# State-space block: the high part of the input written by ScalarE, and the root mean square applied after the output projection

### Which function is being tuned?

```python
x = x + 0.5 * ffn(layernorm(x), wqkv, ...)     # two attention + gated FFN layers
x = x + ssm(layernorm(x), ...)                 # the state-space block
x = x + 0.5 * ffn(layernorm(x), wqkv, ...)

def ssm(x, ln_w, ln_b, W_in, dt_bias, A_log, D, rms_w, W_out):   # 8 heads of 64, state 32
    h = (x - mu) * rsqrt(var + 1e-06) * ln_w + ln_b
    zxbcdt = h @ W_in
    z  = zxbcdt[..., :512]
    xs = silu(zxbcdt[..., 512:1024])
    Bc, Cc = rope(silu(...)), rope(silu(...))
    dt = softplus(zxbcdt[..., -8:] + dt_bias)
    A = -exp(A_log)
    Xc = xh * dt[..., None];  a = dt * A
    M = scores[:, None] * exp(segsum(a))
    Yd = einsum('bhcls,bcshp->bclhp', M, Xc)
    ...                                        # the state passed from chunk to chunk, Yo
    y = (Yd + Yo) + xh * D[None, None, :, None]
    y = y * silu(z)
    y = y * rsqrt(mean(y * y, -1) + 1e-06) * rms_w
    return x + y @ W_out
```

### What was edited?

ScalarE now reads the transposed input twice out of PSUM: once into the high part and once into the full one, and VectorE only subtracts. y is transposed and projected without its division by the root mean square; the factor is multiplied onto the projected output where the residual is added. As x2h is twice silu(x), dt was halved before the product, and D too; neither is now, so y is twice as large at that step and the term under the root is four times as large. The initial counts of the semaphores are shared by five engines, and the matmuls of the first bias and three splits of weights stand elsewhere in the order.

```diff
@@
 EPS_SSM = 1e-6
 LOG1P_TERMS = 8
 
-DTB, NEGA, DHALF = 0, NH, 2 * NH
+DTB, NEGA, DSKIP = 0, NH, 2 * NH
 LNW = 3 * NH
 LNBM = LNW + KT
 RMSW = LNBM + KT
@@
         xc, xcd = V[:, 2, :], V[:, 3, :]
         x2h, z2h = by_cos[:, 0], by_cos[:, 1]
         ysum, dx = by_sin[:, 0], by_sin[:, 1]
-        y2, yn = qk[:, 0], qk[:, 1]
+        y2 = qk[:, 0]
         ysq = o_sb
         oT_f = o_sb[:].rearrange("p h d -> p (h d)")
         bcT = qT[:].rearrange("p c t -> p (c t)")[0:D_STATE, 0:2 * P]
@@
         tbc = pT_flat[:, 1, 2 * P:2 * P + 64]
         bc2 = pT_flat[:, 1, 2 * P + 64:2 * P + 128]
         tiny = pT_flat[:, 1, 3 * P:4 * P]
-        (v_, av_, e_, d_, r_, s_, s2_, p_, dt_, dth_, a_) = [tiny[:, k * NH:(k + 1) * NH] for k in range(11)]
+        (v_, av_, e_, d_, r_, s_, s2_, p_, dt_, a_) = [tiny[:, k * NH:(k + 1) * NH] for k in range(10)]
         ex = [probs_flat[:, 0, k * 3 * NH:(k + 1) * 3 * NH] for k in range(2)]
         ssum, rms, rmsh = [tiny[:, 14 * NH + k:14 * NH + k + 1] for k in range(3)]
         s_tmp = probs_flat[0:D_STATE, 1]
@@
             m_par m_par_done m_loaded m_tab m_stats m_mv m_var m_rstd m_xln m_hn m_xsum
             m_hT_psum m_hTf m_hT_hi m_hT m_b_proj m_x_proj m_z_proj m_tbc m_bmul m_bc m_v m_abs m_e m_dchain m_a
             m_tx m_tz m_x2h m_z2h m_atri m_bcT_psum m_bcT m_misc m_ex m_scT m_d m_L m_yo m_t1 m_MT m_xc m_xcd m_dx
-            m_yd m_upd m_t2 m_t3 m_y2 m_sq m_rv m_rms m_yn m_stmp m_state m_yT_psum m_yT_hi m_yT m_mo m_out m_out_stored
+            m_yd m_upd m_t2 m_t3 m_y2 m_sq m_rv m_rms m_stmp m_state m_yT_psum m_yT_hi m_yT m_mo m_out m_out_stored
             m_u0""".split()
         S = {}
         for nme in names:
@@
         x_in, x_out = t["x_in"], t["x_out"]
         U = t["u_dram"]
 
+        late = [nme for nme in names if nme.startswith("m_")][:15]
+        early = [nme for nme in names if nme not in late]
+
         def start_counts(engine, part):
 
-            for nme in names[part::4]:
+            for nme in early[part::9] + (early[part + 4::9] if part < 4 else []):
                 engine.sem_inc(S[nme], START)
             engine.sem_inc(started, 1)
-            engine.wait_ge(started, 4)
+            engine.wait_ge(started, 5)
 
         def rows(T, row, count=P):
             return T[bass.ds(row, count), :]
@@
                 sp.dma_start(w_out_raw[:], t["w_out"].rearrange("(k p) n -> p k n", p=P)).then_inc(S["m_par"], 16)
                 for dst, name in ((tri, "tri"), (after, "after"), (ones, "ones")):
                     sp.dma_start(dst, t[name]).then_inc(S["m_par"], 16)
-                for o, name in ((DTB, "dt_bias"), (NEGA, "A_log"), (DHALF, "D")):
+                for o, name in ((DTB, "dt_bias"), (NEGA, "A_log"), (DSKIP, "D")):
                     sp.dma_start(small[:, o:o + NH], t[name].rearrange("(a n) -> a n", a=1).to_broadcast([P, NH])).then_inc(S["m_par"], 16)
                 with nc.allow_non_contiguous_dma("parameters laid along partitions, once"):
                     for o, n, name in ((LNW, KT, "m_ln_w"), (LNBM, KT, "m_ln_b"), (RMSW, OT, "rms_w")):
@@
 
             def stack(b):
 
-                if b == 0:
-                    bias_rows(0)
                 pe.wait_ge(S["wqkv_ready"], START + 2 * b + 1)
                 x = 65 * b
                 if b:
@@
                     ins.then_inc(S["m_d"], 1)
 
                 def transpose_y(m):
-                    pe.wait_ge(S["m_yn"], START + m + 1)
+                    pe.wait_ge(S["m_y2"], START + m + 1)
                     for c in range(OT):
                         ins = nc.tensor.transpose(TP[0][:, c * P:(c + 1) * P],
-                                                  yn[:, 2 * c:2 * c + 2, :].rearrange("p h d -> p (h d)"), ident[:])
+                                                  y2[:, 2 * c:2 * c + 2, :].rearrange("p h d -> p (h d)"), ident[:])
                     ins.then_inc(S["m_yT_psum"], 1)
 
                 def out_project(m):
@@
                             transpose_y(m)
                             out_project(m)
 
+            if 0 in blocks:
+                pe.wait_ge(S["const_done"], START + 1)
+                bias_rows(0)
             pe.wait_ge(S["const_done"], START + 3)
             for b in blocks:
                 stack(b)
@@
 
                 def h_out(x):
                     act.wait_ge(S["m_hT_psum"], START + x + 1)
-                    for k in range(KT):
-                        ins = A(mhf[:, k, 0:P], SC[0][:, k * P:(k + 1) * P], ACT.Identity,
-                                bias=small[:, LNBM + k:LNBM + k + 1], scale=small[:, LNW + k:LNW + k + 1])
-                    ins.then_inc(S["m_hTf"], 1)
+                    for dst, done in ((mh[0], "m_hT_hi"), (mhf, "m_hTf")):
+                        for k in range(KT):
+                            ins = A(dst[:, k, 0:P], SC[0][:, k * P:(k + 1) * P], ACT.Identity,
+                                    bias=small[:, LNBM + k:LNBM + k + 1], scale=small[:, LNW + k:LNW + k + 1])
+                        ins.then_inc(S[done], 1)
 
                 def gates_bcdt(x):
 
@@
         @block.vector
         def _(dve):
             V_ = nc.vector
-            dve.wait_ge(started, 4)
+            start_counts(dve, 8)
 
             def split_lo(raw, pair, hi_done, n, done):
                 dve.wait_ge(S[hi_done], START + n)
@@
                         ins.then_inc(S["ln_done"], 1)
 
             def stack(b):
-                if b == 0:
-                    bias_out(0)
                 V_.tensor_copy(small[:], small_raw[:, 0, :]).then_inc(S["small_done"], 1)
                 lo_qkv(2 * b + 1)
-                lo_o(2 * b + 1)
-                lo_1(2 * b + 1)
-                lo_2(2 * b + 1)
                 xT_low(66 * b)
                 sum_squares(65 * b, 1)
                 rope_products(65 * b, 0, 1, "mulk")
@@
                 V_.memset(kT[:, :, QW - 1, :], 0.0)
                 V_.memset(mask_first[:, P:2 * P], MASKED)
                 kT_out(65 * b, 0)
+                lo_o(2 * b + 1)
+                lo_1(2 * b + 1)
+                lo_2(2 * b + 1)
+                if b == 0:
+                    bias_out(0)
+                    V_.tensor_copy(small[:, B1A:SMALL], small_raw[:, 0, B1A:SMALL])
                 for j in range(QW):
                     step(b, 0, j, False)
                 if b == 0:
@@
 
                 def h_split(x):
                     dve.wait_ge(S["m_hTf"], START + x + 1)
-                    V_.tensor_copy(mh[0][:, :, 0:P], mhf[:, :, 0:P]).then_inc(S["m_hT_hi"], 1)
-                    dve.wait_ge(S["m_hT_hi"], START + x + 1)
                     T(mh[1][:, :, 0:P], mhf[:, :, 0:P], mh[0][:, :, 0:P].bitcast(F32), ALU.subtract).then_inc(S["m_hT"], 1)
 
-                STEPS = LOG1P_TERMS + 8
+                STEPS = LOG1P_TERMS + 7
 
                 def gates_bcdt(x, slot, tabs):
 
@@
                     chain(V_.scalar_tensor_tensor(p_, p_, 1.0, s_, ALU.add, ALU.mult), c + LOG1P_TERMS + 5)
                     chain(V_.tensor_scalar(d_, v_, 0.0, None, ALU.max), c + LOG1P_TERMS + 6)
                     chain(V_.scalar_tensor_tensor(dt_, p_, 2.0, d_, ALU.mult, ALU.add), c + LOG1P_TERMS + 7)
-                    chain(V_.tensor_scalar(dth_, dt_, 0.5, None, ALU.mult), c + LOG1P_TERMS + 8)
                     T(a_, dt_, mp[:, NEGA:NEGA + NH], ALU.mult).then_inc(S["m_a"], 1)
 
                 def gate_x(x):
@@
                                             ALU.add, ALU.mult).then_inc(S["m_x2h"], 1)
                     dve.wait_ge(S["m_x2h"], START + x + 1)
                     dve.wait_ge(S["m_xcd"], START + x)
-                    T(xc.rearrange("p (h d) -> p h d", h=NH), x2h, heads(dth_), ALU.mult).then_inc(S["m_xc"], 1)
+                    T(xc.rearrange("p (h d) -> p h d", h=NH), x2h, heads(dt_), ALU.mult).then_inc(S["m_xc"], 1)
 
                 def gate_z(x):
                     dve.wait_ge(S["m_y2"], START + x)
@@
                     V_.scalar_tensor_tensor(z2h.rearrange("p h d -> p (h d)"), sq[:, 0:INNER], 1.0, QK[:, 0:INNER],
                                             ALU.add, ALU.mult).then_inc(S["m_z2h"], 1)
 
-                def y_norm(m):
-                    dve.wait_ge(S["m_rms"], START + m + 1)
-                    V_.tensor_scalar(yn, y2, rmsh, None, ALU.mult).then_inc(S["m_yn"], 1)
-
                 def yT_low(m):
                     dve.wait_ge(S["m_yT_hi"], START + m + 1)
                     T(oT[1][:].rearrange("p c t -> p (c t)"), TP[0][:], oT[0][:].rearrange("p c t -> p (c t)").bitcast(F32),
@@
 
                 def output(m, j):
                     dve.wait_ge(S["m_mo"], START + m + 1)
-                    T(xsum[:, j, :], TP[0][:, 0:DIM], xsum[:, j, :], ALU.add).then_inc(S["m_out"], 1)
+                    dve.wait_ge(S["m_rms"], START + m + 1)
+                    V_.scalar_tensor_tensor(xsum[:, j, :], TP[0][:, 0:DIM], rmsh, xsum[:, j, :], ALU.mult, ALU.add).then_inc(S["m_out"], 1)
 
                 def bcT_out(x):
```

(10 more changed lines are left out.)

### Where does the old version spend its time?

The page is one execution under the profiler, slowest core; times in us unless marked ns, Lnnn a source line. Parts: engine busy times, 40 slices in busy tenths (PEclk is TensorE's granted clock), DMA queues, the critical chain, the costliest instruction groups (busy, mean ns, idle before and its releaser), DMA issues.

```text
span 3493.7 us, 75295 instructions
## 1 busy us (share of the span) xinstructions
PE 3058.5 (88%) x22910; PEld 2610.3 (75%) x22910; DVE 2553.4 (73%) x7737; ACT 2161.8 (62%) x5127; POOL 1903.1 (54%) x1954
## 2 busy tenths in 40 slices
PE   1899999999999998477878776999999889999998
PEld 1688888888888888355555545888888778888887
DVE  3677777777777776588888886777777776777775
ACT  1577878777877776222222225777777777777775
POOL 1466666655566665244444444655665555555655
PEclk9999999999999999788888888999999999999999
DMA  5111111111111111100000003011111110111111
GB/s 178 63 35 37 39 33 33 43 33 33 33 36 33 42 37 42 41 20 20 21 20 20 20 27 126 28 34 35 41 34 37 33 34 30 37 33 37 37 33 43
DMA packets 177056, 138.96 MB, mean 40 GB/s; under 512 B 27411, under 2 KB 173606, under 8 KB 176934
## 3 DMA queue, kind: packets, MB, share of 16 engines
q1 hardware_dynamic: 170544, 136.95, 12.6%
q10 hardware_dynamic: 6390, 0.81, 0.2%
HBM read 83.17 MB, written 46.14 MB: 37 GB/s over the span
## 4 chain that ended last, share of the span: by engine, by line
PE 51%; DVE 19%; issue 12%; ACT 12%; POOL 3%; DMA 2%; SPq 1%; DVEq 0%; ACTq 0%; POOLq 0%; PEldq 0%
PE SC L473 10%; PE TP L473 10%; PE QK L473 9%; ACT probs L937 5%; PE OB L641 4%; PE VB L473 3%; PE OB L473 3%; DVE by_sin L1153 2%; DVE sq_sums L1165 2%; PE SC L609 2%; PE SC L617 2%; PE TP L609 2%; PE TP L617 2%; PE VB L493 2%; PE QK L493 2%
## 5 line engine op out<-in xcount | busy, mean ns | idle before, releaser
L937 ACT ACTIVATE probs<-probs,neg_maxima 128x256 f32<-128x256 f32 x1024 | 506.8, 497 | 88.2 <-DVE neg_maxima L1236 86.9
L1677 POOL TENSOR_TENSOR gg_lo<-gf,gg_hi 128x256 fp32r<-128x256 f32 x320 | 235.4, 736 | 337.2 <-ACT gg_hi L924 337.2
L473 PE MATMUL SC<-hT_hi,w_hi 128*128 128x256 f32 x1024 | 297.5, 291 | 27.9 <-DVE hT_lo L1203 27.9
L473 PE MATMUL SC<-hT_hi,w_lo 128*128 128x256 f32 x1024 | 286.8, 280 | 0.0
L473 PE MATMUL SC<-hT_lo,w_hi 128*128 128x256 f32 x1024 | 286.6, 280 | 0.0
L1211 DVE SCALAR_TENSOR_TENSOR gf<-SC,small,gl 128x256 f32<-128x256 f32 x256 | 117.7, 478 | 230.0 <-ACT gl L917 230.0
L641 PE MATMUL OB<-pT,V 128*64 128x128 f32 x4096 | 253.2, 277 | 25.9 <-ACT pT L944 25.9
L1643 POOL TENSOR_TENSOR inv_norm<-sq_sums_clipped,halfpow 128x8 f32<-128x8 f32 x130 | 213.1, 1640 | 101.7 <-DVE sq_sums_clipped L1168 98.9
L641 PEld LDWEIGHTS OB<-pT,V 128*64 128x64 f32 x4096 | 222.3, 137 | 50.1 <-ACT pT L944 42.1
L917 ACT ACTIVATE gl<-SC,small 128x256 f32<-128x256 f32 x256 | 121.5, 475 | 197.5 <-PE SC L473 196.8
L473 PEld LDWEIGHTS SC<-hT_hi,w_hi 128*128 128x128 f32 x1024 | 193.7, 189 | 41.7 <-issue 34.7
(11 more groups left out here) (271 smaller groups left out, 11190.8 us busy)
## 6 DMA issues: line engine op xcount, KB each, us to landing
u_in<-u_dram SPq DMA_DIRECT2D x136, 128.0 KB, 2.1
u_dram<-x SPq DMA_DIRECT2D x64, 256.0 KB, 2.1
u_shift<-u_dram SPq DMA_DIRECT2D x136, 64.0 KB, 2.3
rope_raw<-in_rope SPq DMA_DIRECT2D x136, 64.0 KB, 2.1
xres<-in_x SPq DMA_DIRECT2D x32, 256.0 KB, 2.7
mid<-xres SPq DMA_DIRECT2D x32, 256.0 KB, 2.2
xres<-mid SPq DMA_DIRECT2D x32, 256.0 KB, 2.7
out<-xres SPq DMA_DIRECT2D x32, 256.0 KB, 2.1
```

The lines of the kernel that those rows point to most:

```text
L473: ins = nc.tensor.matmul(out, left[a], right[c], start=(first and n == 0), stop=(last and n == 2))
L937: ins = nc.scalar.activation(probs[:, hp, hh, :], probs[:, hp, hh, :], ACT.Exp, bias=neg_maxima[:, h:h + 1], scale=-1.0, accum_out=rowsum[ ...
L1677: G.tensor_tensor(gg[1][:, c, :], gf[:, c % 2, :], gg[0][:, c, :].bitcast(F32), ALU.subtract).then_inc(S["gg_ready"], 1)
```

### How long did it take before?

| what | before |
|---|---|
| time, median of 3 | 3498.74 us (3497.84 to 3500.71) |
| the profiled execution, and its span | 3495.53 us, 3493.7 us |
| busy over the span: PE, DVE, ACT, POOL | 3058.5, 2553.4, 2161.8, 1903.1 us |
| 90 to 1400 us (first attention and FFN stage): PE, DVE busy | 1254.25, 969.98 us |
| 1440 to 2040 us (state space): PE, DVE busy | 471.90, 503.65 us |
| first 90 us: PE, DVE busy | 10.21, 37.13 us |

### What was expected?

VectorE was taken to set the pace in the state-space stage, busy 503.65 us of 600. From 3498.7 us, 77 us there and 12 us at the start were subtracted, giving 3410 us, range 3365 to 3452 us.

### What happened to the run time?

The edit saved 3.0% of the run time.

The changed kernel takes 3392.28 us (median of four, 3392.05 to 3398.07), beside 3498.29 us for the kernel before on the same chip (median of four). The ratio is 0.9700, with a 95% interval of 0.9683 to 0.9717: 106 us less. The profiled execution spans 3390.4 us, beside 3493.7 us, so the two traces hold 103.3 us of it.

What follows compares the result with a forecast made beforehand.

Steps and rivals of the forecast that it cites:

- The state-space stage: Per chunk, VectorE sheds 3.03 us of cast, normalisation and idle time; 2.4 us comes through, 77 us in all.
- the worth of the cast: State-space stage: the cast to the high part leaves VectorE, 1.74 us a chunk, mostly waiting that may partly pass on.
- The normalisation: State-space stage: normalising y leaves VectorE, 0.86 us plus 0.43 us idle a chunk; TensorE's transposes, losing 76.7 us, start earlier.
- ScalarE has room: State-space stage: ScalarE takes two more activations of 0.465 us a chunk, 0.93 us, and has room for them.
- The strongest way to a slower kernel: State-space stage: cast's wait moves to neighbours, ScalarE's 0.93 us delays every chunk; adds 30 us, 3517 us; slower: 0.04.
- The start: Before the first projection: bias matmuls, for which VectorE idled 9.73 us, run during input normalisation; with postponed splits, 12 us.
- the step that the postponed splits overlap waits: At the start: splits put behind the first projection, 1.48 and 3.47 us and a third, overlap waits in part.

### Why was the prediction right in its sum and wrong in its terms?

The forecast was 3410 us, from 77 us in the state-space stage and 12 us at the start. The kernel took 3392.28 us, inside the range of 3365 to 3452 us. That it came so near is luck, as the terms show. The two traces split the 103.3 us between them into 7.7 up to the stage, 35.6 in it and 60.0 behind it.

**The main cause of the measured outcome was not in the forecast.** It held no term for the second attention and FFN sweep, in which nothing is computed otherwise, and so took for granted that this keeps its time. That step failed, by the largest piece of all: 14 turns of its loop went from 1179.8 to 1120.4 us. In the kernel before, VectorE fetched 70 packets of instructions in these turns, and stood still for 38.0 and 22.9 us at two places near the loop's head. After, it fetched none there. The change does this by where VectorE's loop lies in its program: 14 instructions later. Four runs show that the place is the cause, and not the work. The kernel before with 16 idle increments ahead of the sweep took 3440.34 us. The kernel before with only the initial counts done as in the change took 3440.19 us. The kernel after with only these counts put back took 3458.70 us, with 70 packets in the sweep again and the state-space loop fetching as well. And the kernel before with only the factor moved behind the output projection, which takes work away but leaves the loop in its place, fetches the same 70 packets. The page of the profile of the kernel before had a sign of it, which the prediction passed over (27 packets after):

```profile
q14 instruction: 97, 0.79, 0.1%
```

The Trainium skill, in "Runtime: NRT & Kernel Launch", section "Instruction fetch mechanics", says that instructions are held in a small buffer of two blocks that is filled in sequence, and that a taken branch to a target outside it waits for a fetch. The trace agrees in this: the stall of 2.66 us stands right behind the branch back to the head of VectorE's loop, with a packet fetched in it, and the next, of 1.56 us, follows 0.5 us later. The packets of this queue are of 8192 bytes in the trace, where the page speaks of blocks of 16 KiB. No run here measured how large a loop may be or where it must start.

**The state-space stage: right in kind, too large in size.** The forecast was that 2.4 of 3.03 us a chunk come through, 77 us. Measured were 35.6 us, 1.1 us a chunk. The step that failed is the worth of the cast. It was said that some of its waiting may pass to the next operation, and 0.6 us a chunk was taken off in all; it was most of it: the cast was put at 1.74 us a chunk and is worth 0.24. VectorE lost 55.9 us of casts and 27.9 us of normalisations, and got back 27.7 us in the subtraction that follows, 13.7 in the product of x and dt, and 5.9 in the normalisation of the input; its busy time fell by 34.6 us. With the cast alone put back on VectorE the stage took 7.6 us more, and not the 56 us that 32 casts of 1.74 us make: its 46.7 us came back, but the subtraction gave up 30.3. The 5.9 us in the normalisation of the input are not the cast's; they are there when only the factor is moved (20.2 us against 14.4). And the product took 45.1 us even with the cast back, so most of its growth has another reason, which no run isolates. Of the stage's 35.6 us the factor's move, made first, gives 23.9, and the cast's, made last, 7.6; whether the 4.1 that remain belong to the halvings or to the difference between runs is open.

The subtraction is held in most chunks, not slower by itself: its shortest and its middle duration were 424 and 425 ns before, and are 426 and 1258 ns after. The Trainium skill, in "SBUF — State Buffer", section "Who interferes with whom", says that a VectorE instruction with two inputs in that memory and a GpSimd instruction that reads it exclude each other. The trace agrees with that for the subtraction, which reads two such tiles: in the turn at 1705 us of the kernel after it started at 1705.52 us and took 1.26 us, while GpSimd's product of 1.30 us had run since 1705.19; no run here moved GpSimd's work away to prove it.

**The normalisation: right in kind, too large in size.** It was said to cost VectorE 1.29 us a chunk with its wait, and to hold up the transposes of TensorE. With this move alone the stage fell from 651.8 to 627.9 us, by 23.9, two thirds of what the stage gained, and the wait of the transposes from 85.5 to 23.9 us. That is 0.75 us a chunk and not 1.29.

**ScalarE has room: right only together with the other part.** The second reading of the input on ScalarE was called free. With the factor moved it is, and gains 7.6 us. With the kernel as changed, but the normalisation in its old place, the stage took 680.7 us, 28.9 us longer than before the change: matmuls that VectorE waits for ran at the lower level of TensorE's clock (1112 ns for 637, and 424 for 278), which none of them did before. The strongest way to a slower kernel that was named beside the forecast, 30 us lost in this way, did not happen in the kernel as changed.

**The start: right in kind, half in size.** The bias matmuls ran at 41.94 us instead of 70.19, as forecast. But the first transposes then waited for a transfer and came at 78.46 instead of 84.29 us. The first projection began 11.2 us earlier, but the step that the postponed splits overlap waits failed in part: VectorE executed them from 90.10 to 96.71 us, and TensorE's next projection waited 5.96 us for it. Of 12 us, 7.7 are left when the stage is reached. Even that is uncertain by some us, since the kernel before with 16 idle increments placed behind that point reached the stage 3.0 us later than without them.

So the sum came near by luck: 60 us that no term held made up for 41 us that the stage did not give and 4 us at the start.

### What carries over to other kernels?

Where a loop's turn changes its time though its work is the same, look at the instruction queue first: packets in every turn and idle time put down to "issue" behind the loop's branch mean that it is fetched anew, and some idle instructions ahead of it can end that, as 16 did here. Time an edit stage by stage, as an edit that shifts the program can win or lose more in another stage than in its own. An operation that is long because another engine holds it up is not worth its duration: take it away and its neighbours may stand in the same place, as the subtraction did here (20.3 to 48.0 us).

### What did the runs show of the hardware that was not expected?

- Sixteen idle increments made a kernel of 3498 us faster by 58 us, and 31 instructions fewer in VectorE's program made one of 3392 us slower by 66 us.
- Fetching anew doesn't always cost the same: five packets a turn cost 4.2 us a turn with one place of the loop (60.9 us of stalls in 14 turns) and 2.6 us with another (38.4 us).
- With less work on VectorE, TensorE's granted clock in the stage fell from 0.84 to 0.80 of full speed: it was at its lower level, 1.2 GHz, for 251 of 616.2 us where it had been for 208 of 651.8, and its busy time rose from 509.31 to 528.60 us for the same 2282 matmuls. Whether part of what VectorE gave up went there was not tried.
- What the lower clock costs depends on what it falls on. With the cast on ScalarE and the normalisation in its old place it held for 281 us of the stage, and 236 of the 576 matmuls of the chunk's output, which VectorE waits for, began in it; in the kernel before it held for 208 us and none of them did.
